# Graph attention on eight cores: another order of the work, a computed identity, five hT buffers in pass 0, and x normalised on GpSimd

**Profile.** The page is one execution under the profiler, slowest core; times in us unless marked ns, Lnnn a source line. Parts: engine busy times, 40 slices in busy tenths (PEclk is TensorE's granted clock), DMA queues, the critical chain, the costliest instruction groups (busy, mean ns, idle before and its releaser), DMA issues. The chain is left out here.

```text
span 799.6 us, 18971 instructions; the slowest of 8 cores (788.3 to 799.6 us)
## 1 busy us (share of the span) xinstructions
PE 709.4 (89%) x7728; PEld 603.3 (75%) x7728; DVE 538.8 (67%) x1130; ACT 524.2 (66%) x920; POOL 61.2 (8%) x36
## 2 busy tenths in 40 slices
PE   0599999999649999999989999997699999978597
PEld 0467666677449998999879999997699999468563
DVE  2976766665159878684597776538697784759524
ACT  2446566665169888875496877717788984689404
POOL 0002231223120000000000000004010000100000
PEclk9978888888679999999999999999899999998799
DMA  5476887876713333342624243337264553000002
GB/s 175 120 227 213 302 239 249 226 253 223 222 66 100 103 118 105 96 131 96 180 89 143 81 141 113 119 107 249 82 209 150 187 163 128 14 2 2 1 2 106
DMA packets 35064, 110.50 MB, mean 138 GB/s; under 512 B 3857, under 2 KB 8209, under 8 KB 34978
## 3 DMA queue, kind: packets, MB, share of 16 engines
q1 hardware_dynamic: 34402, 109.10, 42.8%
q10 hardware_dynamic: 576, 0.20, 0.1%
HBM read 90.31 MB, written 18.97 MB: 137 GB/s over the span
## 5 line engine op out<-in xcount | busy, mean ns | idle before, releaser
L682 ACT ACTIVATE m<-arow,bs 128x512 int8<-128x512 f32 x512 | 321.5, 707 | 3.5 <-PE acc L570 3.3
L570 PE MATMUL acc<-vals,m 128*128 128x130 f16 x4096 | 252.9, 221 | 17.0 <-DVE acc_sb L969 17.0
L570 PEld LDWEIGHTS acc<-vals,m 128*128 128x128 fp8e4 x4096 | 247.3, 98 | 19.0 <-issue 17.4
L485 PE MATMUL yb<-wy,hT 128*128 128x260 f16 (+1 forms) x512 | 137.4, 268 | 30.6 <-DVE bs L873 24.5
L485 PE MATMUL yb<-wx,hT 128*128 128x260 f16 (+2 forms) x512 | 158.1, 309 | 3.5 <-DVE bs L873 3.5
L486 PE MATMUL yb<-wx,hT 128*128 128x260 f16 (+2 forms) x512 | 157.8, 308 | 0.0
L487 PE MATMUL yb<-wx,hT 128*128 128x260 f16 (+2 forms) x512 | 157.8, 308 | 0.0
L487 PE MATMUL yb<-wy,hT 128*128 128x260 f16 (+1 forms) x512 | 137.0, 268 | 0.0
L486 PE MATMUL yb<-wy,hT 128*128 128x260 f16 (+1 forms) x512 | 136.8, 267 | 0.0
L700 ACT ACTIVATE vals<-prod 128x520 f16<-128x520 f32 x128 | 75.3, 638 | 80.4 <-PE acc L570 48.5
L953 DVE SCALAR_TENSOR_TENSOR vals<-vals,prod 128x520 f16<-128x520 f16 x128 | 86.6, 718 | 24.6 <-ACT vals L700 24.6
(11 more groups left out here) (121 smaller groups left out, 680.5 us busy)
## 6 DMA issues: line engine op xcount, KB each, us to landing
hT<-hT_by_tile SPq DMA_DIRECT2D x96, 512.0 KB, 3.9
hidT<-x SPq DMA_DIRECT2D x32, 512.0 KB, 4.8
hT_by_tile<-hT SPq DMA_DIRECT2D x32, 512.0 KB, 6.8
vals<-adj SPq DMA_DIRECT2D x12, 512.0 KB, 6.0
arow<-a_by_head SPq DMA_DIRECT2D x16, 256.0 KB, 4.1
wst<-w_out SPq DMA_DIRECT2D x8, 512.0 KB, 4.1
wst<-w_seq SPq DMA_DIRECT2D x2, 1024.0 KB, 8.6
hidT<-adj SPq DMA_DIRECT2D x4, 512.0 KB, 8.4
```

The lines of the kernel that those rows point to most:

```text
L485: pe.matmul(y, left[:, 0, k, :], hi[:, k, c0:c1], start=k == 0, stop=False)
L570: i = pe.matmul(acc[:, it, m * 2 * DC:(m + 1) * 2 * DC], mask[:, j, it * P:(it + 1) * P], vals[:, u % V_SLOTS, j, m].rearrange("p x d -> p ...
L682: i = act.activation(m1[:, u % M1_SLOTS, j, :].bitcast(I8), arow[:, h % AROW_SLOTS, :], ACT.Sign, bias=bs[:, h, b * BLK + j:b * BLK + j + 1])
```

**Timings so far.**

| | us |
|---|---|
| median of 3 runs | 798.37 (795.11 to 799.61) |
| the profiled execution | 801.61 |
| its span on the slowest core, core 2 | 799.6 |
| spans of the eight cores | 788.3 to 799.6 |

**Task.**

```python
h = relu(layernorm(x))                       # x: 4096 x 1024
seq = (h @ W_seq).reshape(4096, 16, 64)      # 16 heads
score1, score2 = seq @ a1, seq @ a2          # per node and head
scores = leaky_relu(score1[:, :, None] + score2[:, None, :], 0.2)
scores = scores + (1.0 - adj) * -65500.0
hidden = (softmax(scores) @ seq).reshape(4096, 1024)
out = x + elu(hidden @ W_out + b_out)
```

**Change tried.** The normalisation of x (`norm`) goes from ScalarE to GpSimd. The identity matrix for the transposes is computed on VectorE and TensorE, and no longer written to DRAM and read back. GpSimd runs one all-reduce at the start; its arithmetic on the bias goes to ScalarE and VectorE, that on the residual rows to VectorE; the all-reduce of pass 0 stands ahead of the last four adjacency tiles, and ScalarE's first values wait for 12 instead of 16 of these. hT has five buffers in pass 0 (two of them in prod and hid). The b columns of the first four tiles, before of the first two, are projected in a block of their own. W_seq's first part is loaded by two transfers ahead of the second x tile. The sums of a head (`take_low`, `take_sums`) move in the lists of ScalarE and VectorE, both halves together, and part of the output projection goes between the last heads. The diff, cut to its core:

```diff
-HT_SLOTS = 3
+HT_SLOTS, HT_SLOTS_0 = 3, 5
...
-FIRST_B = 2
+FIRST_B = 4
+A_FROM = 4
...
-W_AT = {6 + 2 * k: (1, k) for k in range(K)}
+W_AT = {9 + 2 * k: (1, k) for k in range(K)}
...
+def evicted_behind(v):
+
+    h, b = divmod(v, NB)
+    return h - 1 if b == 0 and h and CHUNK[h] == CHUNK[h - 1] else None
...
+        hTs = [hT[:, s] for s in range(HT_SLOTS)]
+        for part in (prod[:].rearrange("p m j d -> p (m j d)"), hid[:].rearrange("p s t d -> p (s t d)")):
+            hTs.append(part[:, 0:D].bitcast(F16).rearrange("p (x k n) -> p x k n", x=2, k=K))
...
-                def load_w(ks):
-                    for k in ks:
-                        sp.dma_start(w_stage[:, k, :], w_seq[k * P:(k + 1) * P, 0:BCOL[0]]).then_inc(w_loaded[k], 16)
+                def load_w(n):
+                    ks = slice(n * K // 2, (n + 1) * K // 2)
+                    sp.dma_start(w_stage[:, ks, :], w_seq[n * D // 2:(n + 1) * D // 2, 0:BCOL[0]].rearrange("(k p) n -> p k n", p=P)
+                                 ).then_inc(w_loaded[n], 16)
 
                 load_x(0)
-                load_w(range(0, 4))
-                load_x(1)
-                load_w(range(4, K))
-                for t in range(2, 5):
+                load_w(0)
+                load_w(1)
+                for t in range(1, 5):
...
-                pool.memset(diag, 0.0).then_inc(zeroed, 1)
+
+                pool.memset(top[:], 0.0).then_inc(zeroed, 1)
                 pool.wait_ge(zeroed, 1)
-                pool.memset(diag[:, 0:1], 1.0).then_inc(diag_made, 1)
+                pool.partition_all_reduce(top_all[:], top[:], P, RMAX).then_inc(warmed, 1)
...
+                def norm(t):
+                    pool.wait_ge(shift_made, t + 1)
+                    if t >= XN_SLOTS:
+                        pool.wait_ge(turned, 2 * (t - XN_SLOTS) + 2)
+                    s = t % 2
+                    pool.tensor_scalar(xn[t % XN_SLOTS], x_in[:, t % X_SLOTS], rstd[:, s:s + 1], shift[:, s:s + 1], ALU.mult,
+                                       ALU.add).then_inc(xn_made, 1)
+
+                norm(0)
+                norm(1)
+                for q in range(T):
+                    if q + 2 < T:
+                        norm(q + 2)
+                    for n in range(ADJ_EARLY):
+                        if ADJ_AT[n] + 2 == q:
+                            make_adj(n)
+                top_of_all(0)
+                for n in range(ADJ_EARLY, ADJ_CHUNKS):
                     make_adj(n)
-                top_of_all(0)
-                for n in range(ADJ_CHUNKS - 2, ADJ_CHUNKS):
-                    make_adj(n)
-                for c in range(1, NP - 1):
+                for c in range(1, NP):
                     top_of_all(c)
-
-                def scale_own(t):
-                    pool.wait_ge(own_loaded[t], 16)
-                    pool.tensor_scalar(own[t], own[t], -1.0, 1.0 / Y_UNSCALE, ALU.add, ALU.mult).then_inc(own_made, 1)
-
-                pool.wait_ge(bias_loaded, 16)
-                pool.tensor_scalar(bias_parts[:, 0, :], bias, W_SCALE, None, ALU.mult).then_inc(bias_hi_made, 1)
-                pool.wait_ge(bias_hi_made, 1)
-                pool.tensor_scalar(bias, bias, W_SCALE, None, ALU.mult).then_inc(bias_scaled, 1)
-                pool.wait_ge(bias_scaled, 1)
-                pool.tensor_tensor(bias_parts[:, 1, :], bias, bias_parts[:, 0, :], ALU.subtract).then_inc(bias_made, 1)
-                scale_own(2)
-                scale_own(3)
-                top_of_all(NP - 1)
-                scale_own(0)
-                scale_own(1)
...
+                pe.wait_ge(index_made, 8)
+                pe.matmul(xT[:, 0, 0:1], ident[0:1, :], ident[0:1, 1:2], start=True, stop=True).then_inc(column_made, 1)
+                pe.wait_ge(ident_made, 1)
...
                         for k in range(K - 2):
-                            for t in range(2):
-                                project_out(t, k)
+                            project_out(1, k)
                     if u is not None:
                         attend(u)
+
+                        if u == UNITS - 2 * NB - 1:
+                            for k in range(3):
+                                project_out(0, k)
+                        if u == UNITS - NB - 1:
+                            for k in range(3, K - 2):
+                                project_out(0, k)
...
-                def norm(t):
-                    act.wait_ge(shift_made, t + 1)
-                    if t >= XN_SLOTS:
-                        act.wait_ge(turned, 2 * (t - XN_SLOTS) + 2)
-                    s = t % 2
-                    act.activation(xn[t % XN_SLOTS], x_in[:, t % X_SLOTS], ACT.Identity, bias=shift[:, s:s + 1],
-                                   scale=rstd[:, s:s + 1]).then_inc(xn_made, 1)
...
-                        act.wait_ge(adj_made, ADJ_CHUNKS)
+                        act.wait_ge(adj_made, ADJ_EARLY)
...
-                    if before is not None:
-                        take_low(before, 1)
-                        before = None
                     if n and n % T == 0:
                         powers(n // T - 1)
                     for v in MADE[n]:
                         take_vhi(v)
+                        h = evicted_behind(v)
+                        if h is not None:
+                            take_low(h, 0)
+                            take_low(h, 1)
...
+                    if n == 3 * T + 6:
+                        act.wait_ge(bias_loaded, 16)
+                        act.activation(bias_parts[:, 0, :], bias, ACT.Copy, scale=W_SCALE).then_inc(bias_hi_made, 1)
...
+                    if ended is not None and ended % 2:
+                        finish(ended // 2)
+                    ended = None
                     if q is not None and q < T:
+                        if q and q + 2 < T:
+                            scale_of(q + 2)
                         if q + 1 < T:
                             for p in range(2):
                                 take_lo(q + 1, p)
                         if q == 0:
                             spread(2)
-                        if q + 2 < T:
-                            scale_of(q + 2)
+                            scale_of(2)
...
+                    if n == 3 * T + 8:
+                        dve.wait_ge(bias_hi_made, 1)
+                        dve.scalar_tensor_tensor(bias_parts[:, 1, :], bias, W_SCALE, bias_parts[:, 0, :], ALU.mult, ALU.subtract
+                                                 ).then_inc(bias_made, 1)
+                    if n == TAIL:
+                        for t in (2, 3, 0, 1):
+                            dve.wait_ge(own_loaded[t], 16)
+                            dve.tensor_scalar(own[t], own[t], -1.0, 1.0 / Y_UNSCALE, ALU.add, ALU.mult).then_inc(own_made, 1)
                     h = head_ended(u)
-                    if h is not None:
-                        take_sums(h, 0)
-                        before = h
-                take_sums(before, 1)
+                    for v in MADE[n]:
+                        if evicted_behind(v) is not None:
+                            ended = evicted_behind(v)
+                    if h is not None and (h == H - 1 or CHUNK[h] != CHUNK[h + 1]):
+                        ended = h
+                    if ended is not None:
+                        take_sums(ended, 0)
+                        take_sums(ended, 1)
```

More of the change, by code:

```diff
@@ L97, in plan @@
             for j in range(BLK):
-                compared[min(known + 1 + j, T)].append((u, j))
+                compared[known + 4 + (j // 2 if u == 2 else j)].append((u, j))
         else:
-            n = T + u - 2 if u <= COMPARE_LEAD else max(at[u - COMPARE_LEAD], known + (b == NB - 1))
+            n = max(at[u - COMPARE_LEAD], known + (b == NB - 1)) if u > COMPARE_LEAD else T + u - 2
             compared[n] += [(u, j) for j in range(BLK)]
@@ L116 @@
 W_AT |= {3 * T + n: (4, k) for k, n in enumerate((2, 4, 11, 13, 19, 21, 26, 28))}
-WA_AT = {n + 1: c for n, (c, k) in W_AT.items() if k == K - 1 and c < NP} | {1: 0}
+WA_AT = {n + 2: c for n, (c, k) in W_AT.items() if k == K - 1 and c < NP} | {FIRST_B - 1: 0}
 WO_HEADS = (CH[0] - 1, H0[2], H0[2] + 1, H0[2] + 2)
@@ L144, in build_program @@
     hT_d = dram("hT_by_tile", [T, P, 2 * K * P], "Internal", F16)
-    diag_d = dram("diagonal", [P, P + 1], "Internal")
     with ExitStack() as ctx:
@@ L240, in acc_pair, with b0_ps @@
             return acc[:, 2 * p:2 * p + 2, 0:4 * DC].rearrange("p b (m x d) -> p b m x d", m=2, x=2)
+        def b0_ps(t):
+            return acc[:, t, 0:CH[0]]
         def aT_ps(c):
             return (acc[:, 0, :] if c == 0 else xT[:, 0, :])
-        w_loaded = [sem(f"w_loaded{k}") for k in range(K)]
+        w_loaded = [sem(f"w_loaded{n}") for n in range(2)]
         w_later, a12_loaded = sem("w_later"), sem("a12_loaded")
@@ L254, in build_program @@
         adj_made = sem("adj_made")
```

(118 more changed lines are left out.)

16 lines of the change are left out of this document (2 added, 14 removed).

**Outcome.** New time over old: 1.055, so slower.

| | before | after |
|---|---|---|
| median of 4 runs each, us | 796.74 (792.56 to 799.61) | 839.91 (838.09 to 843.14) |
| the profiled execution, us | 801.61 | 838.69 |
| its span on the slowest core, us | 799.6 (core 2) | 836.8 (core 6) |

The ratio is 1.055, 95% interval 1.049 to 1.061: the change makes the kernel 43 us slower, where 26 us less had been forecast.

The account below looks back on a forecast made before the run. TensorE was taken as the limit over most of the span, its waits as what could be won: 798.4 - 18 (bs) - 10 (head boundaries) - 3 (ScalarE) + 3 (start) + 1 (b columns) = 771.4, say 772 us; range 758 to 790 us.

Parts of the forecast that it names:

- The step that failed: Head boundaries: 10 us won of 17.0 us of acc_sb waits at the end; no term for passes 1 to 3.
- now stops early for the low parts: Last heads: ScalarE, busy 36.27 of 40 us, waits early for the low sums, so 10 us won, not 17.
- The rival it named: Normalisation on GpSimd: about 5 us a tile, some 42 us over 32 tiles, near 812 us; slower by over 0.5%: 0.08.
- the 2.8 us of the sum: GpSimd's normalisation: about 2.8 us a tile, if it costs what an adjacency tile costs (2.77 us).
- That it is hidden: GpSimd's normalisation plus half an adjacency tile, 4.2 us, stays under TensorE's roughly 5 us a tile.
- ScalarE's relief: Normalisation moved off ScalarE: gives little, 3 us won.
- The end of the kernel: Last head boundaries: head sums ahead of comparisons, output matmuls fill the gap; 10 us won of 17.0 us of waits.
- The turn from pass 0 to pass 1: All-reduce avoids GpSimd's code-change delay and bias leaves GpSimd: 18 us won of 28.0 us of bs waits.
- 18 + 3 - 3 - 1 = 17 us: Bs waits 18 us won, ScalarE's relief 3 us won, start 3 us lost, b columns of four tiles 1 us lost.
- The start: Before the first transposes: all-reduce warm-up and change back, about 11.4 + 0.4 + 6.8 us; transposes near 21 us, 3 us lost.

**Why the prediction was wrong.**

The forecast was 772 us, in a range from 758 to 790 us; measured were 839.91 us.

**The main cause.** The change moves the sums at the end of each head ahead in the lists of ScalarE and VectorE, to where the first values of the next head are made. Both engines run two units ahead of TensorE there, so both stop until TensorE has ended the head: 12.66 and 8.80 us in one such place of pass 2. Behind the stop stand the comparisons of a coming unit (5.0 us) and the evictions of projected tiles, for which TensorE then waits: on core 6 its waits for bs, the last thing taken out of a projected tile, are 77.3 us in all, against 28.4 before. After such a gap TensorE ran for some us at a granted clock of 0.50. Passes 1 to 3 took 549.5 us on core 6, and 449.5 us with the sums alone in their old places: 100.0 us for ten head boundaries, of which 75.7 are idle time of TensorE and 24.3 its lower clock. As a whole the changed kernel with the sums put back took 751.07 us, 89 us less; the old kernel with only the new places took 876.45 us, 81 us more.

**The step that failed.** The prediction asked which of TensorE's waits the new order takes away and found them at the last three heads; it said that ScalarE "now stops early for the low parts" and charged that only there. The same stop in passes 1 to 3 was not in the sum at all: the term stood at nothing, without a reason. On core 6 it measured +100.0 us, when only the places were put back in the changed kernel (549.5 against 449.5 us from the first to the last all-reduce), and +90.0 us when only they were put into the old one (557.9 against 467.9 us). The passes grew by 81.6 us in all, as the rest of the change made them 18.4 us shorter. It was foreseeable: the diff has both calls under the values made ahead of time, and each waits for TensorE's last unit of the head.

**The rival it named** was the wrong one. It gave 812 us if the normalisation with two per-partition operands took GpSimd about 5 us a tile. It took 1.20 us a tile, less than the 2.8 us of the sum, and VectorE had the maxima at the end of pass 0 4.4 us earlier than before on core 6. That it is hidden was right. Putting it back on ScalarE, in the best kernel of these runs, gave 744.26 against 740.73 us; the intervals overlap, so whether ScalarE's relief is worth the 3 us of the sum is not settled.

**The end of the kernel.** Forecast: 10 us won, of 17.0 us in which TensorE waits at head boundaries for the sums to be taken. With the new places for the last three heads only, the stretch behind the last all-reduce took 104.6 us and the kernel 740.73 us; with the old places throughout, 115.7 and 751.07 us. So the term was right in kind and in size, 10 to 11 us. With the old places TensorE still waited 13.4 us for the sums on core 6, though the output matmuls stood between the last heads there too; with the new ones these waits are gone. In the changed kernel the stretch was 14.9 us shorter than before (119.2 to 104.3 us on core 6); the other 3.5 us aren't from the places. No projections run between these units, so no eviction stands behind the stop.

**The turn from pass 0 to pass 1.** Forecast: 18 us of waits for bs gone, as the all-reduce no longer waits for GpSimd's change of code and the bias leaves GpSimd. On core 6 the all-reduce of pass 0 had started 13.9 us after its input was ready, and starts 0.1 us after it in the changed kernel (12.3 and 3.0 us on core 2), as the step said. With the sums back in their old places, 1.6 us of the waits for bs are left in passes 1 to 3, from 28.4. From the start to the last all-reduce that kernel took 36.8 us less than the old one on core 6 (632.3 against 669.1 us), where the terms of the sum give 18 + 3 - 3 - 1 = 17 us. Of the 36.8 us, 13.8 are the all-reduce that starts sooner, 4.6 lie ahead of it and 18.4 in the three passes. So these terms were too small together. Which part of the change gives the rest (the five buffers, the place of `scale_of`, the b columns, the loads) wasn't run apart.

**The start.** Forecast: the first transposes near 21 us, 3 us later than before, with 11.4 us ahead of GpSimd's first all-reduce and 6.8 us behind it. They started at 14.8 to 20.4 us over the eight cores, against 13.9 to 18.2 us before; core by core that is from 1.2 us sooner to 6.5 us later, 2.3 us later in the mean. The size was met in part by luck: the all-reduce started at 0.96 us with no issue time (time in which the engine waited for nothing that the profile shows) ahead of it, and the whole delay stood behind it. The first normalisation began 3.9 to 9.5 us after its scale and shift were ready.

**What to carry to other kernels.**

Moving an operation ahead in an engine's in-order list moves its wait ahead too, and all that stands behind it waits as well. Before a drain is put earlier, ask at every place where it occurs how far this engine runs ahead of the one that it waits for, and what in the list behind it that other engine needs next. An order that fills the gaps where nothing but the drained work is left can be wrong where a second stream shares the lists, and may be made to hold for the one stretch alone: that was the difference between 839.91 and 740.73 us here.

**What the hardware showed that was not expected.**

- GpSimd's first all-reduce, 0.96 us after the start, took 0.40 us with no issue time ahead of it, and three memsets followed without a gap. The first `tensor_scalar` stood behind 17.14 us of idle time on core 6, of which 9.5 us come after its scale and shift were ready; over the eight cores that part was 3.9 to 9.5 us. In the middle of a run the step from an all-reduce to a `tensor_scalar` took 6.77 us of issue time in the kernel before (core 2) and 12.65 us in the changed one (core 6), and the step the other way 11.38 us in the kernel before. The Trainium skill, "GPSIMD Engine Reference", section 2.1 (Instruction dispatch), states that the first call to a freshly loaded kernel pays an instruction-memory load of approximately 6 us; the 6.77 us are near that, the 11.38 and 12.65 us are not. That these gaps are loads of code is not shown by any run here.
- A `tensor_scalar` of 128x1024 with two per-partition operands, float32 to float32, took GpSimd 1.20 us; with one constant and an 8-bit output 2.77 us. ScalarE took 1.24 us for the first.
- ScalarE and VectorE stood still at the wait at the head of their list in the places looked at, with ready work behind it. The Trainium skill, "TensorE: Matmul & The Clock Gate", part 2, says of TensorE that it is the only engine that reorders, and only its weight loads; the 12.66 us of ScalarE agree: the comparisons behind them needed only a unit that TensorE had already ended.
